# Graph kernel on eight cores: batch-norm constants get a power of their own, operand clears move, waits change order

### What does this kernel compute?

```python
h = jnp.maximum(_layernorm(x, axis=-1), 0.0)
x = x + _L0_gnn_ref(h, adj, ...)
h = jnp.maximum(_layernorm(x, axis=-1), 0.0)
x = x + _L1_gnn_ref(h, adj, W_a, bias)

# _L0_gnn_ref
h = jax.nn.relu(_bn(_conv1d(xc, conv1_w, 0), bn1_g, bn1_b, bn1_m, bn1_v))
h = _bn(_conv1d(h, conv2_w, 8), bn2_g, bn2_b, bn2_m, bn2_v)          # 17 taps
x_conv = jnp.transpose(jax.nn.relu(h + xc), (0, 2, 1))
s = x @ w_se.T + b_se
A = jnp.exp(-dist) * mask                                            # dist of the rows of s
x_nmp = A @ jax.nn.relu(x @ w_msg.T + b_msg)
return gru(concat(x_conv, x_nmp), x)                                 # gates r, z, n; 128 wide

# _bn(h, g, b, m, v)
scale = g / jnp.sqrt(v + EPS)
return h * scale[None, :, None] + (b - m * scale)[None, :, None]

# _L1_gnn_ref
A = Xp @ Xp.T;  A = A / (mag * mag.T);  e = where(A >= 0, A, -0.2 * A)
h = softmax(where(adj > 0, e, MASK_VAL)) @ x + bias;  return elu(h)
```

### Which lines change?

Three edits. (1) The power of the batch-norm constants is an instruction of its own, `norm_power`, into a tile of its own, behind the powers of graphs 0 and 1 on GpSimd; VectorE forms `v + eps` (`norm_vars`) behind `xn1_(1)` instead of ahead of `xn1_(0)`; the power of graph 1 is two columns wide and no longer waits for it. (2) The four clears of `dist_pads` stand behind those powers instead of ahead of them. (3) In `candidate`, `scaled` and `masked` on VectorE and in `conv1`, `conv2_common`, `gate_h`, `gate_n` and `gate_c` on TensorE the order of the waits ahead of the instruction changes, and the set of them does not.

```diff
-NORMS_WITH = 1
...
-        half, eps = sb("half", [P, NT + 2]), sb("eps", [P, NT])
-        bn_s, bn_m, bn_b = (sb(n, [P, 2]) for n in ("bn_s", "bn_m", "bn_b"))
+        half, eps = sb("half", [P, NT]), sb("eps", [P, NT])
+        bn_v, bn_r, bn_s, bn_m, bn_b = (sb(n, [P, 2]) for n in ("bn_v", "bn_r", "bn_s", "bn_m", "bn_b"))
...
-        var1, rstd1 = each("var1", [P, NT + 2]), each("rstd1", [P, NT + 2])
+        var1, rstd1 = each("var1", [P, NT]), each("rstd1", [P, NT])
@@ -375,14 +374,15 @@
             def rstd1_(b):
                 pool.wait_ge(mv1_done, b + 1)
                 pool.wait_ge(eps_made, 1)
-                pool.tensor_tensor(var1[b][:, 0:NT], mv1[b][:, :, 1], eps[:, :], ALU.add).then_inc(var1_done, 1)
+                pool.tensor_tensor(var1[b][:, :], mv1[b][:, :, 1], eps[:, :], ALU.add).then_inc(var1_done, 1)
                 pool.wait_ge(var1_done, b + 1)
                 pool.wait_ge(half_made, 1)
-                if b == NORMS_WITH:
-                    pool.wait_ge(bn_step, 1)
-                width = NT + 2 if b == NORMS_WITH else NT
-                pool.tensor_tensor(rstd1[b][:, 0:width], var1[b][:, 0:width], half[:, 0:width],
-                                   ALU.pow).then_inc(rstd1_done, 1)
+                pool.tensor_tensor(rstd1[b][:, :], var1[b][:, :], half[:, :], ALU.pow).then_inc(rstd1_done, 1)
+
+            def norm_power():
+                pool.wait_ge(bn_step, 1)
+                pool.wait_ge(half_made, 1)
+                pool.tensor_tensor(bn_r[:, :], bn_v[:, :], half[:, :], ALU.pow).then_inc(bn_step, 1)
 
             def rstd2_(b):
                 pool.wait_ge(mv2_done, b + 1)
@@ -439,10 +439,11 @@
                 pool.memset(lr[k][:, :, 1, LR - 4:LR - 2], -0.5)
                 last = pool.memset(lr[k][:, :, 0, LR - 2:LR], -0.5)
             last.then_inc(dist_consts, 1)
+            rstd1_(0)
+            rstd1_(1)
+            norm_power()
             dist_pads(0)
             dist_pads(1)
-            rstd1_(0)
-            rstd1_(1)
             rstd1_(2)
             gate_consts()
             rstd1_(3)
@@ -685,15 +686,15 @@
 
             def norm_vars():
                 dve.wait_ge(small_loaded, 16)
-                dve.tensor_scalar(var1[NORMS_WITH][:, NT:NT + 2], norm["v"], 1.0, BN_EPS,
+                dve.tensor_scalar(bn_v[:, :], norm["v"], 1.0, BN_EPS,
                                   ALU.mult, ALU.add).then_inc(bn_step, 1)
 
             def norm_consts():
-                dve.wait_ge(rstd1_done, NORMS_WITH + 1)
-                dve.tensor_tensor(bn_s[:, :], rstd1[NORMS_WITH][:, NT:NT + 2], norm["g"], ALU.mult).then_inc(bn_step, 1)
                 dve.wait_ge(bn_step, 2)
+                dve.tensor_tensor(bn_s[:, :], bn_r[:, :], norm["g"], ALU.mult).then_inc(bn_step, 1)
+                dve.wait_ge(bn_step, 3)
                 dve.tensor_tensor(bn_m[:, :], bn_s[:, :], norm["m"], ALU.mult).then_inc(bn_step, 1)
-                dve.wait_ge(bn_step, 3)
+                dve.wait_ge(bn_step, 4)
                 dve.tensor_tensor(bn_b[:, :], norm["b"], bn_m[:, :], ALU.subtract).then_inc(norms_made, 1)
 
             def split_bias():
@@ -769,8 +770,8 @@
                                          ALU.add, ALU.mult).then_inc(gq_done, 1)
 
             def candidate(b):
+                dve.wait_ge(z_t_done, b + 1)
                 dve.wait_ge(gq_done, b + 1)
-                dve.wait_ge(z_t_done, b + 1)
                 dve.tensor_tensor(gw[b][:, :], ps_high(BANK_ZI[b]), gw[b][:, :], ALU.add).then_inc(gw_done, 1)
 
             def state_share(b):
@@ -837,15 +838,15 @@
                 dve.tensor_tensor(xpT[b][:, :], ps_cols(BANK_RROW[b]), xpT[b][:, :], ALU.mult).then_inc(xp_steps[b], 1)
 
             def scaled(b, t):
+                dve.wait_ge(imag_mm, b + 1)
                 dve.wait_ge(leaky_done, NT * b + t + 1)
-                dve.wait_ge(imag_mm, b + 1)
                 dve.scalar_tensor_tensor(att[b][:, t, :], ps_cols(BANK_IMAG[b]), imag[b][:, t:t + 1], att[b][:, t, :],
                                          ALU.mult, ALU.mult).then_inc(an_done, 1)
 
             def masked(b, t):
                 k, r = b // G, b % G * NT + t
+                dve.wait_ge(an_done, NT * b + t + 1)
                 dve.wait_ge(pos_done, k + 1)
-                dve.wait_ge(an_done, NT * b + t + 1)
                 dve.tensor_tensor_reduce(
                     out=att[b][:, t, :], in0=att[b][:, t, :], in1=adj_in[k][:, r, :], scale=-1.0,
                     scalar=MASKED, op0=ALU.add, op1=ALU.min, accum_out=rmin[b][:, t:t + 1]).then_inc(att_done, 1)
@@ -877,9 +878,9 @@
             dve.memset(bias_ones[:, :].bitcast(fp32), 1.0).then_inc(ones_made, 1)
             moments1(0)
             moments1(1)
-            norm_vars()
             xn1_(0)
             xn1_(1)
+            norm_vars()
             norm_consts()
             split_bias()
             h_rounded(dve, 0)
@@ -1051,8 +1052,8 @@
                 last.then_inc(hT_mm, 1)
 
             def conv1(b):
+                pe.wait_ge(hT_done[b], 1)
                 pe.wait_ge(small_loaded, 16)
-                pe.wait_ge(hT_done[b], 1)
                 pe.matmul(ps_cols(BANK_CONV1[b]), c1_w, hT[b][:, :], start=True, stop=True).then_inc(conv1_mm, 1)
 
             def messages(b):
@@ -1099,9 +1100,9 @@
                 return last
 
             def conv2_common(k, part, term):
+                pe.wait_ge(sums_split[part], SUMS_LO if term == LH else SUMS_HI)
                 pe.wait_ge(c1_hi_done, G * (k + 1))
                 pe.wait_ge(pads_made, 1)
-                pe.wait_ge(sums_split[part], SUMS_LO if term == LH else SUMS_HI)
                 if term == HL:
                     pe.wait_ge(c1_lo_done[k], 1)
                 last = terms(ps_cols(BANK_COMMON[k]), c2_sh, c2_sl, cv_hi[k][:, 0], cv_lo[k][:, 0], term,
@@ -1127,20 +1128,20 @@
                     last.then_inc(conv2_mm, 1)
 
             def gate_h(b, out, n, start, stop):
+                pe.wait_ge(h_split[b], LO)
                 pe.wait_ge(gate_split[0], LO)
-                pe.wait_ge(h_split[b], LO)
                 of = slice(n * D, (n + 1) * D)
                 return product(out, g_wh[:, 2, of], g_wl[:, 2, of], h_hi[b][:, :], h_lo[b][:, :], start, stop, True)
 
             def gate_n(b, out, n):
+                pe.wait_ge(n_lo_done, b + 1)
                 pe.wait_ge(gate_split[1], LO)
-                pe.wait_ge(n_lo_done, b + 1)
                 of = slice(n * D, (n + 1) * D)
                 product(out, g_wh[:, 1, of], g_wl[:, 1, of], n_hi[b][:, :], n_lo[b][:, :], False, False, True)
 
             def gate_c(b, out, n):
+                pe.wait_ge(c_split[b], LO)
                 pe.wait_ge(gate_split[2], LO)
-                pe.wait_ge(c_split[b], LO)
                 of = slice(n * D, (n + 1) * D)
                 return product(out, g_wh[:, 0, of], g_wl[:, 0, of], c_hi[b][:, :], c_lo[b][:, :], False, True, True)
```

### What did one profiled run look like?

How to read it: one execution, slowest core, us unless ns; L and a number is a source line. 1 busy time by engine, 2 the same in 40 slices (tenths; PEclk the granted TensorE clock), 3 DMA queues, 4 the chain that set the end, 5 groups by cost and what they waited for, 6 DMA issues and landing times.

```text
span 73.1 us, 1642 instructions; the slowest of 8 cores (72.3 to 73.1 us)
## 1 busy us (share of the span) xinstructions
PE 64.9 (89%) x468; PEld 60.3 (82%) x468; DVE 58.6 (80%) x217; ACT 45.1 (62%) x130; POOL 17.2 (23%) x58
## 2 busy tenths in 40 slices
PE   1996498999989999999999999999999999889800
PEld 1994287999879999999999999999999889658600
DVE  0163779989999999959294999897989899999950
ACT  0600399535889948256508353269839899999920
POOL 5995100192730000000000600401122643300000
PEclk9999999999999999999999999999999999999999
DMA  0998999898100000000000000000000000000223
GB/s 7 260 157 268 287 333 317 283 336 266 50 4 0 0 0 4 0 9 0 0 0 0 0 0 9 0 0 0 0 0 4 0 0 9 0 0 0 88 85 114
DMA packets 2888, 5.29 MB, mean 72 GB/s; under 512 B 320, under 2 KB 1728, under 8 KB 2880
## 3 DMA queue, kind: packets, MB, share of 16 engines
q1 hardware_dynamic: 2592, 4.99, 23.2%
q10 hardware_dynamic: 288, 0.20, 0.9%
HBM read 4.66 MB, written 0.52 MB: 71 GB/s over the span
## 4 chain that ended last, share of the span: by engine, by line
PE 68%; DVE 10%; DMA 7%; issue 5%; ACT 3%; POOL 1%; ACTq 1%; DVEq 1%; POOLq 0%
PE bank L1097 24%; DMA smalls<-small_dram 7%; PE bank L1041 6%; PE bank L1039 6%; PE bank L1040 6%; PE bank L1237 5%; PE bank L1090 5%; PE bank L1233 2%; PE bank L1082 2%; POOL rstd L384 1%; PE bank L1050 1%; PE bank L1056 1%; DVE msg L303 1%; DVE xn L868 1%; DVE edge L849 1%
## 5 line engine op out<-in xcount | busy, mean ns | idle before, releaser
L389 POOL TENSOR_TENSOR var<-mv,eps 128x2 f32<-128x2 f32 x4 | 0.9, 218 | 27.2 <-DVE mv L816 27.2
L1045 PE MATMUL bank<-ident 128*128 128x128 f32 x26 | 4.8, 367 | 1.5 <-POOL ident L423 1.5
L1045 PEld LDWEIGHTS bank<-ident 128*128 128x128 f32 x26 | 4.6, 279 | 1.5 <-POOL ident L423 1.5
L1258 PE MATMUL bank<-r_t,raw 128*128 128x128 f32 x32 | 5.3, 292 | 0.3 <-ACT raw L218 0.3
L1097 PE MATMUL bank<-cv_hi,c_wl 128*128 128x256 f32 x34 | 5.4, 289 | 0.0
L1097 PE MATMUL bank<-cv_hi,c_wh 128*128 128x256 f32 x34 | 5.3, 285 | 0.0
L395 POOL TENSOR_TENSOR imag<-mag,half 128x2 f32<-128x2 f32 x4 | 3.1, 775 | 8.9 <-ACT adjT L530 8.9
L1097 PE MATMUL bank<-cv_lo,c_wh 128*128 128x256 f32 x34 | 5.1, 288 | 0.0
L1258 PEld LDWEIGHTS bank<-r_t,raw 128*128 128x128 f32 x32 | 4.1, 190 | 1.1 <-ACT raw L218 0.9
L221 ACT ACTIVATE hT<-bank 128x256 f32<-128x256 f32 x4 | 1.5, 385 | 5.6 <-PE bank L1050 5.5
L1097 PEld LDWEIGHTS bank<-cv_hi,c_wl 128*128 128x128 f32 x34 | 4.6, 189 | 0.1
(11 more groups left out here) (180 smaller groups left out, 230.5 us busy)
## 6 DMA issues: line engine op xcount, KB each, us to landing
adjT<-adj_t_dram SPq DMA_DIRECT2D x2, 512.0 KB, 9.2
adj_in<-adj_dram SPq DMA_DIRECT2D x2, 512.0 KB, 11.9
raw<-w_taps_dram SPq DMA_DIRECT2D x3, 256.0 KB, 6.6
g_w<-w_gates_dram SPq DMA_DIRECT2D x1, 576.0 KB, 9.9
out_dram<-msg SPq DMA_DIRECT2D x4, 128.0 KB, 2.0
x_in<-x_dram SPq DMA_DIRECT2D x3, 128.0 KB, 6.8
raw<-w_taps_dram SPq DMA_DIRECT2D x1, 320.0 KB, 6.0
mids<-mid_dram SPq DMA_DIRECT2D x1, 196.0 KB, 4.6
```

What stands on the lines that cost most here:

```text
L1045: pe.matmul(bank[:, n, 0:P], ident[:, :], ident[:, :], start=True, stop=True)
L1258: last = pe.matmul(bank[:, BANK_PV[NT * b + t], 0:D], probT[b][:, m, t * P:(t + 1) * P], h2b[b][:, m, :], start=(m == 0), stop=(m == NT - 1))
```

### What were the times without the change?

| | before |
| --- | --- |
| runs (us) | 74.78, 74.87, 76.64 |
| span of the slowest core in the profile (core 4) | 73.1 us |
| spans of all cores | 72.3 to 73.1 us |
| mean granted clock of TensorE, by core | 0.986 to 1.000 |
| busy: PE / PEld | 64.9 us (89%) / 60.3 us |
| busy: DVE / ACT / POOL | 58.6 (80%) / 45.1 (62%) / 17.2 us (23%) |
| chain that ended last, by engine | PE 68%, DVE 10%, DMA 7%, issue 5%, ACT 3%, POOL 1% |
| its longest stretch without PE | DMA smalls<-small_dram 7% |

### What happened to the run time?

Slower: a run takes 0.55% more time than it did.

The changed kernel takes 75.33 us (median of 21 runs), the kernel before 74.87 us (median of 21 runs, taken beside it). The ratio is 1.0055, with a 95% interval of 1.0036 to 1.0074: slower by about 0.4 us, where 0.55 us less had been forecast. The span of the slowest core went from 73.1 to 73.4 us (core 1).

A forecast was written before the change was run, and what follows sets the result against it. The prediction took TensorE to bound the kernel from about 12 us on. Convolution terms starting 0.55 us sooner, with nothing for the order of waits, gave 74.87 - 0.55 = 74.3 us, range 73.8 to 75.0.

The forecast's parts named there:

- TensorE bounds the kernel from about 12 us on: TensorE's convolution terms begin at 11.90 and follow nearly without a gap, so most of an earlier start reaches the end.
- graph 1's rows done 1.4 us sooner: Ahead of the convolution terms: rows of graph 1 done near 6.8 instead of 8.2, after a second power ending near 6.1.
- the batch-norm constants started near 7.8: Behind graph 1's rows: 6.8, about 0.2 for v + eps, 0.1 and a power of 0.71 give 7.8 instead of 8.13.
- ScalarE's first scaled output near 8.4: On ScalarE, ahead of the convolution terms: the first scaled output moves from 9.25 to about 8.4.
- the first power start near 4.5: On GpSimd: with the clears gone from ahead of it, the first power starts near 4.5 and ends near 5.2.
- VectorE's list behind the constants move forward by 0.33 us: On VectorE behind the batch-norm constants: its list moves by 0.33 us only, as the constants go from 8.13 to 7.8.
- the changed order of waits nothing: Waits on VectorE and TensorE: same events, TensorE seldom idle, so no gain counted, at most 0.1 us either way.
- a late wait named first costs up to 2 us: VectorE and TensorE waits at the end: 0.05 us each for about forty, time 76.4 us; slower by over 2%: chance 0.04.
- the forecast gain of 0.55 us: Start of TensorE's convolution terms: 0.3 to 0.7 us sooner, say 0.55, most of it reaching the end.

### Why was the prediction wrong?

The prediction was 74.3 us (73.8 to 75.0) against 75.33 measured. The main cause of the measured outcome is that the moved clears on GpSimd now run beside a copy of the bias rows on VectorE, which on the slowest core is held until they are over: 1.44 us instead of 0.22 us. With the clears alone put back ahead of the powers, and all else of the change kept, the kernel took 74.45 us, 0.9943 (0.9922 to 0.9964) of the time before.

- The forecast said that TensorE bounds the kernel from about 12 us on, so that a shift of its convolution terms reaches the end. This held. (The 11.90 it starts from is the second group of terms, the low ones; the first three products run at 11.02.) On the slowest core the low terms started 0.63 us later (11.90 to 12.53), and the last VectorE instruction began 0.39 us later; the 0.24 us between them came from elsewhere, see below.
- It had graph 1's rows done 1.4 us sooner, near 6.8, the batch-norm constants started near 7.8 instead of 8.13, and ScalarE's first scaled output near 8.4. Right in kind on the slowest core, and each step too large: the rows ended at 7.08, the constants began at 7.96 and the output at 8.65, against 8.21, 8.13 and 9.25 before. One reason is that the clears had cost little where they were: the forecast had the first power start near 4.5 without them, and it started at 4.80, since GpSimd then waited for the moments; before, it had started at 4.92. The constants gained nothing over all cores: they began at 7.44 to 8.13 before (median 7.77) and at 7.52 to 8.38 after (median 7.97).
- It had VectorE's list behind the constants move forward by 0.33 us. This is the step that failed. The forecast counted what the clears had cost where they had been, and gave them no term, and no reason for none, where they went; it did not ask what VectorE runs beside them. The bias copy ended at 9.87 instead of 8.82, 1.05 us later and not 0.33 sooner. The rounding of graph 0's features slid with it, from 9.17 to 10.22, and so did the rest of VectorE's list down to the operand of the low terms, `cv_lo`, from 11.33 to 11.96. TensorE also waited 0.9 us for the bias operands, but the path to the terms is VectorE's list. In the kernel before, VectorE had waited 0.32 us for ScalarE's output on this stretch; now it no longer waits for it, so a sooner output could not help. Three experiments show that the clears are the cause and the form of the copy the condition. Put back, they leave the copy at 0.22 us on all eight cores. Moved alone in the kernel before, they hold the two instructions that form graph 1's rows, 1.98 us instead of 0.60 on five cores and 1.04 on three, and the kernel took 75.76 to 77.61 us in eight runs, beside a median of 75.07; in seven of the eight TensorE's clock had fallen on some cores too. With the clears where the change puts them and three copies written as a maximum of an operand with itself, the bias instruction takes 0.29 us beside the same clears, and the kernel 0.9954 (0.9932 to 0.9976) of the time before. The Trainium skill, in "SBUF — State Buffer", section "SBUF: two separate sides", says that VectorE and GpSimd share one pair of ports as an exclusive lock, that a VectorE instruction needs it in a two-port mode or, against a GpSimd instruction that reads SBUF, with two SBUF inputs, and that whoever comes second fully blocks. "VectorE: DVE Perf Modes", section "Mode 2×_2P", also in the Trainium skill, puts copies and `tensor_scalar` from SBUF in that mode, fp32 included, and leaves out `tensor_tensor`. The rows agree on which forms are held beside clears, which read nothing: copy and `tensor_scalar` were held (1.44 and 1.98 us), `tensor_tensor` was not (0.16 and 0.29 us). Two-input work beside a GpSimd instruction that reads was not tried.
- It gave the changed order of waits nothing, at most 0.1 us either way, and feared that a late wait named first costs up to 2 us (0.05 us for each of forty waits, a price taken from no row; 74.87 - 0.55 + 2 is 76.3, where it has 76.4). The size was too small and the feared sign wrong. With the order changed alone, a core needs 58.04 to 58.11 us from the start of its terms to its last instruction instead of 58.26 to 58.33, about 0.2 us less. The time of that kernel, 0.9988 (0.9958 to 1.0018), doesn't resolve it, so the gain is shown in the traces and not in the times. It made the loss of the changed kernel smaller than the late terms alone would have. Which of the reordered waits it comes from was not tried.
- Not seen in the prediction: what the separate power really buys. It makes the constants no earlier on a core whose batch-norm vectors come early (7.44 before, 8.08 with the separate power and the clears in front), and there the terms start 0.23 us later (11.21 to 11.44). But together with `v + eps`, which now stands behind graph 1's rows, it takes the load of the vectors off the path of graph 1. Before, the start of the terms was spread from 11.21 to 11.90 over the cores of one run, and with only the order of waits changed one core reached 12.29; with the separate power and the clears in front it was 11.44 to 11.50 on all eight, and with the clears behind and the three copies rewritten 11.24 to 11.64. Since the slowest core is the metric, that evenness is the gain. With the clears in front the last VectorE instruction began at 69.53 on the latest core, instead of 70.17 before: 0.40 of the 0.64 us come from the start of the terms there (11.50 instead of 11.90) and 0.24 from behind it. That splits single executions; the times do not part the two, as the interval of the waits alone (0.9958 to 1.0018) overlaps that of this kernel (0.9922 to 0.9964). That this kernel comes near the forecast gain of 0.55 us is partly luck, since over a third of the 0.64 us is what the forecast put at nothing.

### What carries over to other kernels?

Before work is moved into idle time of GpSimd, look at what VectorE runs in that stretch. Beside clears, single-input fp32 copies and `tensor_scalar` were held here and two-input instructions were not; GpSimd work that reads was not tried. A row whose duration differs between cores (0.51 us on one, 1.44 on another) is a sign of such a collision. Where the metric is the slowest core, a chain that doesn't depend on a late transfer is worth a little more length on every core. Cutting the colliding work into pieces did not help (1.0137 of the time before); writing the copies with two inputs (0.9954) or putting the clears ahead of the stretch (0.9943) did.

### What did the runs show of the hardware?

- A held VectorE copy is not let in at the end of each GpSimd instruction. With 16 clears of 128 columns in a row, twelve of them ran while it was held on seven of the eight cores, and it took 1.92 us. Each long clear of the changed kernel starts 0.46 to 0.47 us after the one before, where no copy gets in, and lasts 0.52 to 0.53, so the rows leave no gap between them; whether that is why the copy seldom gets in was not tried. The Trainium skill, in the section on SBUF's two sides named above, has the lock held for a whole instruction; here the wait went on over many instructions of the other engine.
- Once in, the copy seems to hold the clear in turn, and briefly: where the copy got in before a clear of the changed kernel, that clear took 0.60 us instead of 0.52.
- TensorE's clock fell more often in the kernels whose start left it idle for long (up to 2.34 us with the clears moved alone, 1.91 us with the clears in pieces, 0.90 us on the slowest core of the changed kernel). A core's mean granted clock was below 0.98 in 16 of 64 cases (eight runs of eight cores) with the clears moved alone and in 5 of 32 with the clears in pieces, against 5 of 184 and 1 of 56 in the kernel before, taken beside each, and 2 of 168 in the changed kernel. It was so in none of 48 with the clears ahead of the powers and none of 96 with the copies rewritten. That the idle time is the cause is not shown. With the clears moved alone, core 7's products stood idle for 1.68 us while the rows were held and went on at 9.25. The granted clock was 1.00 until 10.5 us and 0.50 from 11.0 to 13.5, the lower of its two levels, 1.2 GHz, while TensorE had work, and it was back at 1.00 from 14.0. In tenths, for 40 slices of the span:

```profile
PE   1999099999989999999999999999999999898900
PEclk9999985799999999999999999999999999999999
```

In that stretch the products of the message weights took 1.07 us for four, against 0.61 us on core 4, whose clock stayed up although it had idled for 2.29 us. What decides between the two was not tried.
